# A gated scan layer with routed experts on one core: weight splits, sums and small loads put in another order

**Profile.** One profiled execution on the slowest core, in us unless ns is written; L12 is line 12 of the kernel. 1 busy time (PEld: TensorE's weight loads), 2 busy tenths in 40 slices (PEclk: granted clock), 3 DMA queues, 4 the chain that ended last, 5 costly groups with the idle time before them and its releaser, 6 DMA issues.

```text
span 695.5 us, 16435 instructions
## 1 busy us (share of the span) xinstructions
PE 612.1 (88%) x4404; PEld 557.1 (80%) x4405; DVE 520.5 (75%) x1574; ACT 320.3 (46%) x647; POOL 415.7 (60%) x525
## 2 busy tenths in 40 slices
PE   1779999999999999999998818999999969999992
PEld 1678998888988898888886708998888868898892
DVE  8767888888898889888888864776676637677672
ACT  5454466645754566546655403343433324343340
POOL 3312765676556755676565761666666646666765
PEclk9988999999999999999999878999999989999997
DMA  7911422343134412841112236777777468878860
GB/s 250 326 47 54 145 68 102 123 146 122 55 115 144 147 50 104 277 165 58 59 70 92 100 119 223 227 228 239 253 219 250 123 188 240 240 214 256 252 206 15
DMA packets 77919, 109.75 MB, mean 158 GB/s; under 512 B 11496, under 2 KB 54814, under 8 KB 77863
## 3 DMA queue, kind: packets, MB, share of 16 engines
q1 hardware_dynamic: 61990, 66.84, 32.3%
q0 software_dynamic: 15872, 42.24, 16.2%
HBM read 58.37 MB, written 54.85 MB: 163 GB/s over the span
## 4 chain that ended last, share of the span: by engine, by line
PE 35%; issue 20%; POOL 20%; DVE 12%; ACT 8%; DMA 3%; POOLq 1%; SPq 1%; DVEq 0%; ACTq 0%
PE zv L414 14%; POOL best_rows L1498 10%; PE tr L408 5%; PE dn L414 5%; POOL second_rows L1492 4%; ACT ring L695 3%; PE gu L414 3%; POOL x_c L1483 2%; DVE states L1196 2%; ACT state_parts L747 2%; PE zv L470 2%; POOL out L1576 2%; DVE act_s L1022 1%; PE cb L408 1%; DVE rstd L934 1%
## 5 line engine op out<-in xcount | busy, mean ns | idle before, releaser
L414 PE MATMUL zv<-w_hi,bx 128*128 x640 | 125.6, 299 | 0.0
L470 PE MATMUL zv<-wgd,xT 128*128 128x256 f32 x768 | 113.7, 302 | 0.0
L1576 POOL DMA_INDIRECT sums<-y,target x80 | 78.6, 982 | 51.7 <-DVE y L1378 25.1
L1576 POOL DMA_INDIRECT out<-y,target x80 | 78.6, 982 | 45.1 <-issue 23.6
L470 PEld LDWEIGHTS zv<-wgd,xT 128*128 128x128 f32 x768 | 103.9, 196 | 1.8
L414 PEld LDWEIGHTS zv<-w_hi,bx 128*128 128x128 f32 x640 | 95.6, 193 | 5.2 <-issue 0.4
L408 PE MATMUL tr<-ident,ring 128*128 128x128 f32 x448 | 67.2, 279 | 30.3 <-DMA ring<-best_rows 15.8
L1498 POOL DMA_INDIRECT best_rows<-ring,slot x64 | 77.5, 1211 | 18.7 <-issue 17.1
L1362 DVE TENSOR_TENSOR bx<-tr,bx 128x512 fp32r<-128x512 f32 x80 | 55.3, 691 | 36.0 <-ACT bx L876 21.1
L876 ACT ACTIVATE bx<-tr 128x512 fp32r<-128x512 f32 x79 | 47.2, 598 | 75.3 <-PE tr L408 75.3
L408 PEld LDWEIGHTS tr<-ident,ring 128*128 128x128 f32 x448 | 51.5, 143 | 34.9 <-issue 30.6
(11 more groups left out here) (209 smaller groups left out, 1454.2 us busy)
## 6 DMA issues: line engine op xcount, KB each, us to landing
ring<-best_rows SPq DMA_DIRECT2D x80, 258.0 KB
ring<-second_rows SPq DMA_DIRECT2D x80, 130.0 KB
ring<-sums SPq DMA_DIRECT2D x80, 128.0 KB, 3.0
xs<-in_x SPq DMA_DIRECT2D x16, 512.0 KB, 3.8
best_rows<-fill_rows SPq DMA_DIRECT2D x2, 2064.0 KB, 15.9
second_rows<-fill_rows SPq DMA_DIRECT2D x2, 1040.0 KB, 11.4
raw_w<-in_gate_w SPq DMA_DIRECT2D x16, 128.0 KB, 3.8
raw_w<-in_up_w SPq DMA_DIRECT2D x16, 128.0 KB, 4.5
```

What stands on the lines that cost most here:

```text
L414: last = pe.matmul(dst, lhs(a, c), rhs(b, c), start=m == 0, stop=m == len(steps) - 1)
L470: end = pe.matmul(two[:, h], xT[a][:, c, rows], wgd[b][:, c, at:at + D], start=False, stop=at == 0 and h == 1 and (a, b, c) == (1, 0, KC - 1))
L1576: pool.indirect_dma_start(out=rows, out_offset=bass.IndirectOffsetOnAxis(ap=target[:, r, h:h + 1], axis=0), in_=y[:, r, h, :], in_offset=N ...
```

**Starting point.**

| | us |
|---|---|
| three runs | 696.83, 698.24, 698.50 (median 698.24) |
| the profiled execution, its own time | 697.29 |
| span from its first to its last instruction | 695.5 |
| PE busy, share of the span | 612.1 (88%) |
| DVE / POOL / ACT busy | 520.5 / 415.7 / 320.3 |
| mean granted TensorE clock | 0.960 of full speed |

**Reference program.**

```python
x = x + attn(layernorm(x))     # x: 16 x 512 x 256; gates, a scan over 16 states along the 512 steps
h = layernorm(x)
shared = (silu(h @ shared_gate) * (h @ shared_up)) @ shared_down
p, idx = top_k(softmax(h @ router), 2)          # 8192 tokens, 16 experts, two for each token
for e in range(16):
    routed += coeff[:, e] * ((silu(h @ gate[e]) * (h @ up[e])) @ down[e])
out = x + shared + routed
```

**Patch.** It changes the order of instructions at the turn, at the change of halves and inside the expert stage, and adds a few instructions.

1. **Weight splits.** In stage 15 the four `expert_lo` go to other places (the first ahead of `logits_out`, the second between the two `add_shared`). After the table the small `repeated` operations come first, and the last five splits wait for `best_left`, which POOL raises by a tiny memset behind its last `send_best`.
2. **Sums ahead of tables.** In the last stage both `add_shared` stand after table step 6 instead of after steps 18 and 20.
3. **Unread products.** `keep_running` issues matmuls of `ones` by `ones` into banks that nobody reads: 6 and 6 around the last `back_transposes`, 3 inside `last_shared_down`, 8 and 3 around the table's rows, 30 ahead of the expert stage.
4. **Small loads.** PE loads 4 registers every two pairs instead of 12 every four, right behind `down`; `inner_turned(q - 1)` stands between the two halves of `gate_up(q)`.
5. **Late sums.** For pairs 40 to 43 DVE writes the weighted result alone (`weighted_out`) and adds the `sums` later (`sums_added`, two pairs on); POOL waits for that (`y_summed`). SP loads the second rows of slots 0 to 3, waits for the sends of slots 4 to 7, loads the `sums` of slots 0 to 3, and then for slots 4 to 7 second rows and `sums` in turn.

```diff
+            at = starts_of(P)
+            for m in range(4):
+                wait_apart(sp, by_sent[m], 2 * W * n)
+                load_second(8 * n + m, m, at[2 * m:2 * m + 2])
+            for m in range(4, 8):
+                wait_apart(sp, by_sent[m], 2 * W * n)
+            for m in range(4):
+                load_sums(8 * n + m, m, at[2 * m:2 * m + 2])
+            at = starts_of(P + 8)
+            for m in range(4):
+                load_second(8 * n + 4 + m, 4 + m, at[2 * m:2 * m + 2])
+                load_sums(8 * n + 4 + m, 4 + m, at[2 * m:2 * m + 2])
...
+            def keep_running(bank, count):
+                for _ in range(count):
+                    pe.matmul(bank[:], ones[:], ones[:, None, :].to_broadcast([P, 4, P]), start=True, stop=True)
...
+            def experts_of(pairs, entry):
+                pe.load([reg for r in pairs for reg in regs[r % 4]], weights_at[0:1, bass.ds(entry, 2 * len(pairs))])
...
+                    gate_up(q, r, 0)
+                    if known(q, 1):
+                        inner_turned(q - 1, (r + 1) % 2)
+                    gate_up(q, r, 1)
+                    if known(q, 2):
+                        down(q - 2, (r + 6) % 8)
+                    if r % 2 == 0:
+                        experts_of((r + 1,) if last and r == 6 else (r + 1, r + 2), 16 * i + 2 * r + 2)
...
-                    steps_to_table(s, 3, 18)
+                    steps_to_table(s, 3, 6)
                     add_shared(0)
-                    steps_to_table(s, 18, 20)
                     add_shared(1)
-                    steps_to_table(s, 20, 22)
-                    expert_lo(3)
+                    steps_to_table(s, 6, 22)
...
+            dve.wait_ge(best_left, 1)
             dve.wait_ge(wd_hi_ready, E // 4)
...
+            def weighted_out(q, r, n):
+                dve.wait_ge(bdn_done, q + 1)
+                dve.wait_ge(by_sent[r], 2 * W * n)
+                for h in range(2):
+                    ins = dve.tensor_scalar(y[:, r, h, :], (gu, dn)[r % 2][:, h * D:(h + 1) * D],
+                                            ring[:, 2 * r + h, META1 + 1:META1 + 2], None, ALU.mult)
+                ins.then_inc(by_ready, 1)
+            def sums_added(q, r):
+                dve.wait_ge(by_ready, q + 1)
+                dve.wait_ge(sums_in[r], 2 * W)
+                dve.tensor_tensor(y[:, r, :, :], y[:, r, :, :], ring[:, 2 * r:2 * r + 2, 0:D], ALU.add).then_inc(y_summed, 1)
...
+            for r in range(2, 8):
+                pair(middle + r, r, middle // 8, True, results=r >= 6)
+                if r < 6:
+                    weighted_out(middle + r - 2, r - 2, middle // 8)
+                if r >= 4:
+                    sums_added(middle + r - 4, r - 4)
...
                 if last:
+                    pool.memset(left_mark[:], 0.0).then_inc(best_left, 1)
                     send_second(2)
                     send_second(3)
...
+                if isinstance(q, int) and second and r < 4:
+                    wait_apart(pool, y_summed, r + 1)
```

More of the change, by code:

```diff
@@ L623, in _, with expert_at @@
             btr, bgu, bth, bdn = (tr[0], tr[1]), (zv[0], zv[1]), (cb, misc), (gu, dn)
-            regs = [pe.alloc_register(f"weight_reg{k}") for k in range(12)]
+            regs = [[pe.alloc_register(f"weight_reg{k}_{h}") for h in range(2)] for k in range(4)]
+            def experts_of(pairs, entry):
+                pe.load([reg for r in pairs for reg in regs[r % 4]], weights_at[0:1, bass.ds(entry, 2 * len(pairs))])
+            def expert_at(r, h):
+                return pe.snap(regs[r % 4][h], min_val=0, max_val=(E - 1) * D)
             def rows_transposed(q, r, n):
@@ L654, in down @@
                 for h in range(2):
+                    at = expert_at(r, h)
                     last = three_passes(bdn[p][:, h * D:(h + 1) * D], lambda a, c: b_innerT[a][:, p, h * P:(h + 1) * P],
-                                        lambda b, c: down_parts[b][:, bass.ds(at[h], D)], depth=1)
+                                        lambda b, c: down_parts[b][:, bass.ds(at, D)], depth=1)
                 last.then_inc(bdn_done, 1)
             def eight_pairs(i, last=False):
-                for g in range(2):
-                    first = isinstance(i, int) and i == 0 and g == 0
-                    behind = 0 if first else 4
-                    use = regs[:8 + behind]
-                    pe.load(use, weights_at[0:1, bass.ds(16 * i + 8 * g - behind, 8 + behind)])
-                    at = [pe.snap(w, min_val=0, max_val=(E - 1) * D) for w in use]
-                    for m in range(4):
-                        r = 4 * g + m
-                        q = 8 * i + r
-                        here = behind + 2 * m
-                        if not (last and r == 7):
-                            rows_transposed(q + 1, (r + 1) % 8, i + (r == 7))
-                        if known(q, 1):
-                            inner_turned(q - 1, (m + 1) % 2)
-                        if first and m == 0:
-                            pe.wait_ge(w_lo_ready, E // 2)
-                            pe.wait_ge(wd_lo_ready, E // 4)
-                        gate_up(q, m % 2, at[here:here + 2])
-                        if known(q, 2):
-                            down(q - 2, m % 2, at[here - 4:here - 2])
@@ L680, in eight_pairs @@
-                return at
+                for r in range(8):
+                    q = 8 * i + r
+                    end = last and r == 7
+                    if not end:
+                        rows_transposed(q + 1, (r + 1) % 8, i + (r == 7))
+                    if isinstance(i, int) and i == 0 and r == 0:
+                        pe.wait_ge(w_lo_ready, E // 2)
+                        pe.wait_ge(wd_lo_ready, E // 4)
+                    gate_up(q, r, 0)
+                    if known(q, 1):
+                        inner_turned(q - 1, (r + 1) % 2)
+                    gate_up(q, r, 1)
+                    if known(q, 2):
+                        down(q - 2, (r + 6) % 8)
+                    if r % 2 == 0:
+                        experts_of((r + 1,) if last and r == 6 else (r + 1, r + 2), 16 * i + 2 * r + 2)
@@ L1380, in results_out, with pair @@
                 ins.then_inc(by_ready, 1)
-            def pair(q, r, n, second, last=False):
+            def weighted_out(q, r, n):
[9 more added lines that the diff above has]
+                dve.tensor_tensor(y[:, r, :, :], y[:, r, :, :], ring[:, 2 * r:2 * r + 2, 0:D], ALU.add).then_inc(y_summed, 1)
+            def pair(q, r, n, second, last=False, results=True):
                 p = r % 2
@@ L1412, in _ @@
                     pair(8 * i + r, r, i, False)
-            for q in range(PAIRS // 2, PAIRS // 2 + 8):
-                pair(q, q % 8, q // 8, q % 8 >= 2)
+            middle = PAIRS // 2
+            for r in range(2):
+                pair(middle + r, r, middle // 8, False)
+            for r in range(2, 8):
[4 more added lines that the diff above has]
+                    sums_added(middle + r - 4, r - 4)
             with dve.Fori(HALF // 16 + 1, HALF // 8 - 1) as i:
```

79 lines of the change are left out of this document (44 added, 35 removed).

**Predicted.** PE was taken to lose time at the turn, to expert-stage loads and waits, and at the change of halves. Terms -6.0 - 1.0 - 7.6 + 8.3 = -6.3 against the profiled 697.29 us gave 691.0, range 682 to 703.

**After the run.** The kernel now needs 1.6% less time.

The changed kernel takes 686.33 us (median of four runs, 685.08 to 686.76), the kernel before 697.57 in the same measurement. The ratio is 0.984, its 95% interval 0.983 to 0.985: 10 to 12 us faster. The forecast was 691.0 with a range of 682 to 703, so sign and range held; the gain is 11.2 us where 6.3 were forecast. The profiled execution took 686.18 us, its span is 684.4, 11.1 less than before.

A forecast was written before the change was run, and what follows sets the result against it.

The forecast's parts named there:

- The turn: Before the expert stage: moving sums and splits lets POOL's last best send start earlier, -6.0 us (-7.2 to -4.4).
- +0.4: Stage 15: splits moved there run beside POOL's sends of the batch before and hold them, 0.4 us net loss.
- One smaller step: Turn: two second sends queued behind POOL's memset wait for the splits until about 412, costing nothing.
- Unread products: Turn: extra matmuls may keep PE's clock up before the experts, -1.0 us (-2.4 to +3).
- The feared end of the range (+3): Turn: the 30 products at the low clock last to 418, after rows come at 413; range's end +3 us.
- Expert stage: First half, pairs 1 to 41: smaller register loads and moved transposes give laps of 24.2 us, -7.6 us (-14 to 0).
- The first rival: Expert stage: loads hide wholly and no slot is late, laps 22.9 us, total 681 us; chance 0.16.
- the second (25.5): Expert stage: faster pairs crowd the DMA queues, rows land later, laps near 25.5 us, total 705 us; chance 0.16.
- Change of halves: Pair 41 to the end: slot 4's second rows queue behind all first-half sends on SP, +8.3 us (+5.1 to +16).
- The third rival: Turn: something other than the splits holds POOL's send, so only 1.2 us is won there; total 696 us, chance 0.11.

The follow-up runs named there:

- the two experiments: Changed kernel without any unread products: 691.00 us (0.991); changed kernel without only the 30 ahead of the expert stage: 689.81 us (0.989).
- the kernel with second rows early: Changed kernel, but SP loads second rows of slots 4 to 7 as their sends land and all sums afterwards, late sums kept on DVE: 679.74 us (0.973).
- the experiment: Changed kernel with both shared sums back behind table steps and the last five splits again beside POOL's best sends: 696.44 us (1.000).
- the kernel with large loads: Changed kernel with one load of 12 registers every four pairs again, transposes kept between the halves of gate_up: 689.48 us (0.990).

**Why the prediction was right, and where it was off.**

**The turn, -6.0 forecast, -8.6 measured.** The mechanism was right: sums and splits hold the sends. Of the 8.58 us by which the last best send starts earlier, 5.11 are the held send (from first to last best send 8.91 us before, 3.80 after), 1.24 the idle time for the sums, and 2.23 that POOL reaches its second sends of the last stage earlier (395.51 against 397.74). Of these, 0.49 us were there when stage 15 began (its first send of second rows stands at 381.88 against 382.37), which says little, since over all the traces that start varies from 380.45 to 382.55; 1.74 were won in it. The forecast had +0.4 for that stage: splits moved into it hold sends, and the unread products were put at nothing, since they lie in waits for DVE. That last step failed. With the splits moved and no unread products the stage takes 15.83 us against 15.37 before, so the loss by the splits is near the +0.4; with the products it takes 13.63. They fill waits of PE, but with its clock up PE's own work behind them is shorter, and DVE and then POOL wait for that. In the trace of before, DVE and POOL at the end of that stage, then POOL after:

```profile
393.63 1.16 DVE L1088 TENSOR_TENSOR w_lo<-raw_w,w_hi 128x1024 fp32r<-128x1024 f32 x1
...
396.32 0.52 POOL L1504 TENSOR_TENSOR ring<-odds,ring 128x4 f32<-128x4 f32 x1 [0.70 <-DVE ring L1080]
...
394.28 0.32 POOL L1554 TENSOR_TENSOR ring<-odds,ring 128x4 f32<-128x4 f32 x1
```

A split of 1.16 us stood ahead of the reciprocal (L1080) that POOL waits for, 0.70 us; after, it waits no longer. That the split has left isn't enough for this: without unread products it has left too, and POOL waits 1.61 us. Whether the unread products would bring as much with the split in its old place was not tried.

One smaller step was wrong without cost: the second sends did not wait for the splits until 412. The last one got in at the boundary between `wd_lo` and the first `w_lo` and ended at 405.59.

**Unread products, -1.0 forecast.** All 56 bring 3.2 to 3.6 us by the two experiments, about half of it in the turn's term above. Behind the last best send, where the forecast looked, it is 1.1 us against before (12.73 to 11.59) and 1 to 2 by the experiments. The feared end of the range (+3) didn't come: the 30 took 6.64 us and not 8.1, and ended before the rows came. I argued that PE would idle 3 us behind them, until rows at 413, and lose the clock; it idled 0.31. Part of the 3 us was a slip: 413 is the time for pair 1's rows, and pair 0's, which PE takes first, come 7.31 us behind the last send's start (417.76 - 410.45), so at 411.8 by the forecast. The rest is that the sends, and with them the rows, came 2.6 us earlier than forecast, for the reason above. That the 30 still ended first is luck: at the price of 8.1 us they would have ended 1.2 us behind the rows.

**Expert stage, -7.6 forecast for 24.2 us a lap.** Measured 24.0 and 24.1. The first rival (22.9, loads hidden wholly) and the second (25.5) both fall. The waits for rows were over-priced: 1.0 us over four laps, 0.25 a lap, where the forecast had 0.5 (24.2 against 23.7). In other executions of the same first half a single wait of some 2 us comes on top. The wait for `binner` was rightly named as what holds the sequencer back: put back, it makes 25.5. The term's heading, small loads, named the lesser part. The price of a load was wrong in itself: loads of 4 registers last 1.10 us in the median, not 0.71, more than those of 12 (0.85 before). It cost little, since most of it is hidden: at most 2.1 us of idle time for the 16 loads of four laps, 0.13 each, where 0.2 was forecast. The -10.1 between pair 1 and pair 41 contain some 1.1 us of clock.

**Change of halves, +8.3 forecast, +7.6 measured.** The step that carried the sign of this term held in each number: PE's first gap 10.17 us (10.6 forecast), the first `out` send 29.15 us after pair 41's transposes (30.4), a second gap of 4.04 at pair 48 (3.4), the send of pair 43 at 43.2 (42.9). That pair 51 would wait for it on PE was not said. That SP's order is the cause is shown by the kernel with second rows early, where that gap is gone; what else the late sums do was not foreseen before that run.

**The sum.** -6.3 against -11.1: 2.6 of the missing 4.8 us lie in the turn (2.1 in stage 15, which came out at -1.74 where +0.4 was forecast, and 0.5 in when that stage began), 1.5 the clock and the laps of the first half, 0.7 the change of halves. The third rival (the send held by something else) falls with the 6.20 us of the experiment.

**What to carry to other kernels.**

Work that fills an engine's waits to keep its clock up isn't free of effect because it lies in waits: price it by what the engine does right behind it and by who waits for that. A load that is put off until a result needs it must not be put ahead of loads that the fast engine needs sooner; and work that is made late must stand in its engine's list by when its data land, not behind work that itself waits for what the late work releases. An engine's visible cost of a register load hangs on what its sequencer waits for beside it: moving that wait brought 12 us, making the loads small some 2 to 3, at the edge of what the times tell apart.

**What the runs showed of the hardware.**

- A send on POOL that runs beside splits of 128 x 1024 on DVE ends 0.82 to 0.95 us after the end of one of them, not always of the first: 5.93 us before and 6.20 with the splits put back (behind the fifth), but 1.18 and 1.88 us for second sends that got in behind the first. What decides between the two was not found.
- A load of 4 registers on PE is not shorter than one of 12: 1.10 us against 0.85 before and 0.91 in the kernel with large loads. Why was not tried.
- Unread products in PE's waits of the last stages bring the start of POOL's last stage forward by 2.2 us (stage 15 takes 13.63 in place of 15.83): PE's granted clock is 1.00 in place of 0.70 in the 5.9 us ahead of that stage's sends.
- One and the same first half varied by up to 4 us over four laps (96.0 to 100.1), half of it from a single wait for rows; without the profile such a wait would read as an effect of an edit far behind it.
